# Six fetch buffers, fills on ScalarE, and one shared element ahead of the experts of layer 1

## The chip, the cores and the metric

The kernel runs on one core of a Trainium2 chip. Its time is the device time of one launch in microseconds. Three runs of the kernel before took 1576.69 to 1585.77 us, with a median of 1584.58 us. The work is written for five engines, each with its own list of instructions: TensorE (PE in the rows; PEld is its weight load), VectorE (DVE), ScalarE (ACT), GpSimd (POOL) and SyncE (SP, which here only issues DMAs). They meet at semaphores.

## The reference

Four sequences of 512 tokens with 256 features (2048 tokens) go through two layers, each a cross attention followed by a mixture of experts, with a residual sum around each. What the change touches lies in layer 1:

```
x = x + xattn1(layernorm(x), ctx)       # 16 heads of 16 features
t = layernorm(x)                        # 2048 x 256
scores = softmax(t @ gate_w.T)          # 15 experts
w, idx = top_k(scores, 3); w = w / (sum(w) + 1e-20)
h = t @ fc1_w[e].T + fc1_b[e]           # 512 wide: xh, g
y += w * ((gelu(g) * xh * geglu_mult[e]) @ fc2_w[e].T + fc2_b[e])     # for the three experts of a token
ys = (gelu(gs) * xs * s_geglu_mult) @ s_fc2_w.T + s_fc2_b             # shared part, every token, 512 wide
x = x + y + ys
```

## The kernel before, in words

The program runs in blocks, one behind the other: attention of layer 0, its experts, attention of layer 1 (`layer1`), and the experts of layer 1 with the shared part (`ffn1`). Inside a block every engine goes through its own list in the written order.

**Start of `layer1`.** The block steps through beats t from -10 on, and each engine does in beat t what the schedule names. Queries and keys are made in units of 128 features: ScalarE writes the high part of a unit (`keep_unit`, line 1652), VectorE the remainder (`remain`, line 1748), SyncE stores both to device memory (line 1538) and loads them back into the stacks QS and KS (`load_stack`, line 1553), which have four slots. Partitions 32 to 63 and 96 to 127 of a slot also hold constants, ones in KS and zeros in QS, that must be there before the first load into the slot; VA, the values with a column of ones, needs ones beside its value columns. VectorE writes all these constants with five memsets (lines 1710 to 1714) ahead of everything else it does in the block. Behind them stand, in order: two `remain` (beats -9 and -8), the values (`keep_v`, line 1762), the eight first sums of gathered rows (line 1246), the statistics (line 1723) and the normalised x (line 1739). TensorE transposes that, and ScalarE copies it out (line 1658, beat -4).

**`ffn1`, front.** The router's result is turned into 62 tiles of 128 rows, each tile for one expert. The shared part is worked in four elements of 512 tokens. An element has four input steps (TensorE line 1994, Gelu on ScalarE line 2111, gate on VectorE line 2172) and four output steps (TensorE line 2003, sum into X on VectorE line 2180). `FRONT` elements come ahead of the experts, the others behind. SyncE loads the biases B1 and B2 (lines 1928 and 1930) once the routing that used their memory is done, and VectorE waits for both before the first expert bias. GpSimd adds the shared bias to the elements: two at the start, two behind the first fetches.

**`ffn1`, expert tiles.** For tile j, GpSimd fetches 128 rows of x into a slot of XS (`fetch`, line 1963). TensorE transposes them (`turn`, 2038), ScalarE copies the result (2129), TensorE does the first product (`first`, 2047), VectorE adds the bias (2254), ScalarE does the Gelu (2148), VectorE the product of the halves (2260), TensorE transposes back (`turn_back`, 2056), ScalarE copies (2135), TensorE does the second product (`second`, 2065), VectorE adds the second bias into a slot of YS (2268), and GpSimd sends the 128 rows to the device memory yk (`send`, line 1970). XS and YS have `DEEP` slots each. TensorE's step j holds `turn(j+1)`, `first(j)`, `turn_back(j-1)`, `second(j-2)`, in this order; VectorE's step j holds the bias of j, the product of j and the YS of j-2. The first `HEAD` tiles are written out, then a loop runs with `DEEP` tiles a turn, then the rest is written out. GpSimd's list is written out in full: `DEEP` fetches, the two last shared biases, and then for each j `fetch(j + DEEP)` and `send(j)`:

```
            for j in range(TILES1):
                if j + DEEP < TILES1:
                    fetch(j + DEEP)
                send(j)
```

A fetch into a used slot waits for the transposes that read it; a send waits for its YS; the YS of a used slot waits for the send that read it (`y_sent`).

**`ffn1`, end.** When all sends have landed, SyncE loads the three rows of each token back, 16 loads of one token tile each. The list `final` orders VectorE's work: the steps of the shared elements behind, with the weighted sum of one token tile (line 2296) after each step from the second on, as long as there are any. SyncE stores each token tile when it is complete (line 1939).

Of the kernel before, what the change touches and what calls it, by code (L numbers as in the profile page):

```python
# [17 lines left out]
F32 = mybir.dt.float32  # L18
# [4 lines left out]
ALU = mybir.AluOpType  # L23
# [3 lines left out]
P = 128  # L27
# [6 lines left out]
HP = 16  # L34
# [1226 lines left out]
def layer1(nc, env, ins, ex):  # L1261
# [6 lines left out]
    with ExitStack() as ctx:  # L1268
# [231 lines left out]
        def _(sp):  # L1500
# [39 lines left out]
            def load_stack(w, n):  # L1540

                b, g = divmod(n, GPB)
                slot = n % SLOTS1
                i = units.index((w, g // 2, b))
                sp.wait_ge(stored[i % PARTS1], 16 * (i // PARTS1 + 1))
                wait(sp, s2_ready, 2 * BEATS1 * (n - SLOTS1 + 1))
                if n < SLOTS1:
                    sp.wait_ge(kones, 1)
                dst, done = ((QS, q_loaded) if w == "q" else (KS, k_loaded))
                for j in range(2):  # L1550
                    for i, part in enumerate(TERMS1[w]):
                        src = scr[w][part, n, :, :].rearrange("(a r d) t -> r d a t", r=2, d=HP)[j]
                        sp.dma_start(dst[64 * j + HP * i:64 * j + HP * (i + 1), slot, :, :].bitcast(F32), src).then_inc(done[slot], 16)
# [91 lines left out]
        @block.scalar  # L1645
        def _(act):
            def keep_unit(i):

                w, h, b = units[i]
                out = S1.full(act, ("unit", i))  # L1650
                wait(act, stored[i % PARTS1], 16 * (i // PARTS1))
                act.activation(parts[:, i % PARTS1, 0, :], out[:, 0, :], ACT.Identity, bias=bias[w][:, h:h + 1]).then_inc(hi_done, 1)

            def keep_xnt(b):
                out = S1.full(act, ("xnt", b))
                if b:
                    S1.emptied(act, ("unit", units.index(("q", 1, b - 1))))
                act.copy(XNT[:, :, :], out[:, :, :]).then_inc(S1.done(("xnt", b)), 1)

            def negate(n):  # L1660

                act.wait_ge(misc_ready, misc_at[("mt", n)] + 1)
                if n >= 2:
                    act.wait_ge(nm_loaded[n % 2], 16 * SHIFT * (n // 2))
                act.activation(NM[:, n % 2, :], MISC[0:2 * GH * TPB, 0:P], ACT.Copy, scale=-1.0).then_inc(misc_free, 1)

            def exps(s):
                n, i = divmod(s, BEATS1)
                kt, hp = pairs(i)
                at = 4 * n + kt  # L1670
                if i % 2 == 0:
                    wait(act, pv_done, at - SLICES + 1)
                for j in range(2):
                    act.wait_ge(s2_ready, 2 * s + j + 1)
                    act.activation(PT[:, at % SLICES, 2 * hp + j, :], S2[:, j, :], ACT.Exp, scale=HP ** -0.5).then_inc(exp_done, 1)  # L1675

            def keep_out(n):
                act.wait_ge(pv_done, TPB * (n + 1))
                if n >= 2:
                    act.wait_ge(misc_ready, misc_at[("ot", n - 2)] + 1)  # L1680
                act.copy(OSB[:, n % 2, :], PV[:, :]).then_inc(osb_done, 1)

            def keep_ont(b):
                out = S1.full(act, ("ont", b))
                if b:
                    S1.emptied(act, ("out", b - 1))
                act.copy(ONT[:, :, :], out[:, :, :]).then_inc(S1.done(("ont", b)), 1)

            def keep_xft(b):
                out = S1.full(act, ("xft", b))  # L1690
                act.copy(XFT[:, :, b * SEQ:(b + 1) * SEQ], out[:, :, :]).then_inc(S1.done(("xft", b)), 1)

            side = {"unit": keep_unit, "xnt": keep_xnt, "ont": keep_ont, "xft": keep_xft}

            for t in range(T0, T_END):
                s = t - LA
                if t % BEATS1 == 1 and 1 <= t // BEATS1 <= NG1:
                    negate(t // BEATS1 - 1)
                if s >= 11 and (s - 11) % BEATS1 == 0 and (s - 11) // BEATS1 < NG1:
                    keep_out((s - 11) // BEATS1)  # L1700
                if 0 <= s < NC1:
                    exps(s)
                for name, b in tasks(t):
                    if name in side:
                        side[name](b)

        @block.vector
        def _(dve):
            link = Link(dve, chain)
            dve.memset(VA[:, :, :, :, :], 1.0).then_inc(va_ones, 1)  # L1710
            dve.memset(KS[32:64, :, :, :].bitcast(F32), 1.0)
            dve.memset(KS[96:128, :, :, :].bitcast(F32), 1.0)
            dve.memset(QS[32:64, :, :, :].bitcast(F32), 0.0)
            dve.memset(QS[96:128, :, :, :].bitcast(F32), 0.0).then_inc(kones, 1)
            stats_at = []

            def stats(b, i):
# [34 lines left out]

            def keep_v(b):

                if b == 0:
                    dve.wait_ge(va_ones, 1)
                out = S1.full(dve, ("v", b))
                if b >= 2:
                    dve.wait_ge(pv_done, TPB * GPB * (b - 1))
                src = out[:, :, :].rearrange("p a (c h d) -> p (a c) h d", c=2, d=HP)  # L1760
                row = bv[:, :].rearrange("p (h d) -> p h d", d=HP).unsqueeze(1).to_broadcast([P, TPB, E_HEADS, HP])
                dve.tensor_tensor(VA[:, b % 2, :, :, 0:HP], src, row, ALU.add).then_inc(S1.done(("v", b)), 1)
# [74 lines left out]
        self.source, self.target = sb("source1", [P, TILES1], U32), sb("target1", [P, TILES1], U32)  # L1837


FRONT = 2  # L1840
HALVES = 2
CHUNKS = K1 * HALVES
TC = NT // HALVES
# [2 lines left out]
def ffn1(nc, env, ins, out):  # L1846
# [3 lines left out]
    with ExitStack() as ctx:  # L1850
# [14 lines left out]
        GE, AT = share("GE1", [P, 2, SEQ]), share("AT1", [P, JS, SEQ])  # L1865
        HB, GX, A = turns("HB1", [P, 2, 2 * FF1]), turns("GX1", [P, 2, FF1]), turns("A1", [P, 2, FF1])
        AX1, XST = turns("AX1", [P, 2, KF, P]), turns("XST1", [P, 2, KD, P])
        DEEP = 4
        XS, YS = sb("XS1", [P, DEEP, D]), sb("YS1", [P, DEEP, D])
        YK = W1[:, :, :, :].rearrange("p k e f -> p (k e f)")[:, 0:NT * K1 * D].rearrange("p (t k d) -> p t k d", t=NT, k=K1)  # L1870
        pg, pw, ta = ps("pg1", [P, 4, SEQ]), ps("pw1", [P, 2, SEQ]), ps("ta1", [P, 2, SEQ])
        H, TP, Y, TA = pg[:, 0:2, :], pg[:, 2:4, :], pw, ta
# [13 lines left out]
        yk_loaded = [sem(f"yk_loaded{t}") for t in range(NT)]  # L1886
        fetched, y_sent = env.fetched, env.y_sent
        block = ctx.enter_context(nc.Block())
        HEAD = 4
        LOOPS = (TILES1 - HEAD) // DEEP  # L1890
        LAST_YS = {c: 16 * ((TILES1 - c + DEEP - 1) // DEEP) for c in range(DEEP)}

        def steps(eng, step):

# [26 lines left out]
        @block.sync  # L1921
        def _(sp):
            for k in range(KF):
                sp.dma_start(W2[:, k, :, :], ins["fc2T"].rearrange("e (k p) d -> k p e d", p=P)[k]).then_inc(w2_loaded, 16)
            for k in range(KD):
                sp.dma_start(W1[:, k, :, :], ins["fc1T"].rearrange("e (k p) f -> k p e f", p=P)[k]).then_inc(w1_loaded, 16)
            sp.wait_ge(decoded, 1)
            sp.dma_start(B1[:, :, :], ins["fc1_b"].partition_broadcast(P)).then_inc(b1_loaded, 16)
            sp.wait_ge(expert_done, 1)
            sp.dma_start(B2[:, :, :], ins["fc2_b"].partition_broadcast(P)).then_inc(b2_loaded, 16)  # L1930

            sp.wait_ge(h_ready, TILES1)
            for c in range(DEEP):
                sp.wait_ge(y_sent[c], LAST_YS[c])
            for t in range(NT):
                sp.dma_start(YK[:, t, :, :], env.yk.rearrange("(k t p) d -> t p k d", k=K1, p=P)[t]).then_inc(yk_loaded[t], 16)
            for i, t in enumerate(finished):
                sp.wait_ge(fin, i + 1)
                sp.dma_start(out.rearrange("(t p) d -> t p d", p=P)[t], env.X[:, t, :]).then_inc(sent, 16)
            sp.wait_ge(sent, 16 * NT)  # L1940

        @block.gpsimd
        def _(pool):
# [24 lines left out]
            def send(j):  # L1968
                pool.wait_ge(y_done, j + 1)
                pool.indirect_dma_start(  # L1970
                    out=env.yk[:, :], out_offset=bass.IndirectOffsetOnAxis(ap=env.moves.target[:, j:j + 1], axis=0),
                    in_=YS[:, j % DEEP, :], in_offset=None, bounds_check=K1 * TOK - 1, oob_is_err=False,
                ).then_inc(y_sent[j % DEEP], 16)

            pool.wait_ge(env.xf_stored, 16 * BATCH)
            pool.wait_ge(decoded, 1)
# [183 lines left out]
        def _(dve):  # L2160
# [101 lines left out]
            def keep(r, c):  # L2262
                j = r * DEEP + c
                e = dve.value_load(env.expert[0:1, bass.ds(j, 1)], min_val=0, max_val=E1 - 1)  # L2264
                dve.wait_ge(y_ready, j + 1)
                if not (isinstance(r, int) and j < DEEP):
                    dve.wait_ge(y_sent[c % DEEP], 16 * (r + c // DEEP))
                dve.tensor_tensor(YS[:, c % DEEP, :], Y[:, c % 2, 0:D], B2[:, bass.ds(e, 1), :].squeeze(1), ALU.add).then_inc(y_done, 1)  # L2268

            def step(r, c):  # L2270
                j = r * DEEP + c
# [10 lines left out]
            dve.wait_ge(y_ready, TILES1)  # L2282
            for c in range(FRONT):
                dve.wait_ge(shared_done, TPB * (c + 1))
            for s in final:
                if s[0] == "in":
                    shared_gate(s[1], s[2])
# [28 lines left out]
def program(nc, ins, out):  # L2316
    env = Work()
    with ExitStack() as ctx:
# [6 lines left out]
        env.wt1, env.moves = sb("wt1", [P, K1, NT]), Moves(sb)  # L2325
        env.eps = sb("eps", [P, 1])
        env.xf_stored, env.shared_loaded = sem("xf_stored"), sem("shared_loaded")
        env.fetched, env.y_sent = ([sem(f"{n}{i}") for i in range(4)] for n in ("fetched", "y_sent"))
        env.filled_rows = sem("filled_rows")
        env.scattered_rows = [sem(f"scattered_rows{b}") for b in range(BATCH)]  # L2330
        env.gathered = [sem(f"gathered{i}") for i in range(GDEEP)]
# [59 lines left out]
```

## Time and profile before

| | |
|---|---|
| median of three runs | 1584.58 us (1576.69 to 1585.77) |
| the profiled execution | 1587.45 us, its span 1585.5 us |
| TensorE busy | 1266.1 us, 80% of the span |
| VectorE busy | 752.3 us, 47% |
| ScalarE busy | 524.1 us, 33% |
| GpSimd busy | 405.8 us, 26% |
| mean granted TensorE clock | 0.825 |
| DMA | 123.41 MB, mean 78 GB/s |

The span is the time from the first to the last instruction of the profiled execution; the execution's own time is a little longer. An engine's busy time counts its data instructions, not the waits, the register work or the issue of DMAs; a GpSimd DMA that fetches or scatters rows is counted while GpSimd works on it. The granted clock is the share of TensorE's full speed that it was allowed.

### The profile page before, as it was taken

To read this page: it belongs to the slowest core of one execution; us is meant where nothing else is said; L and a number is where in the kernel's file an instruction comes from. 1 tells how busy PE (TensorE), PEld (TensorE's weight loads), DVE (VectorE), ACT (ScalarE), POOL (GpSimd) and SP (SyncE) were. 2 spreads that over 40 slices of the span, in tenths; PEclk is the share of its full clock that TensorE was granted. 3 is DMA by queue.
4 is the path that set the end of the run, shared out by engine and by line. 5 is a ranking of instruction groups with operands and counts; after the bars stand their busy time and mean duration, and the time that the engine had idled before them with its cause. 6 is when DMAs were issued, how large, how long until landed. Compare 5 with 4: busy or idle time off the path is not lost. (4 is left out here: it accounts for less than half of the span.)

```text
span 1585.5 us, 20608 instructions
## 1 busy us (share of the span) xinstructions
PE 1266.1 (80%) x6794; PEld 806.1 (51%) x6795; DVE 752.3 (47%) x1377; ACT 524.1 (33%) x1080; POOL 405.8 (26%) x443
## 2 busy tenths in 40 slices
PE   5798982799999999536989889977967777667687
PEld 2233431799999999422435344434633333333344
DVE  5566522555556664436665656517422222222226
ACT  1374440444444443002553545452211111111110
POOL 3224345322233330121210220001333333333210
PEclk7586555899999999866987889797987777777789
DMA  3402001332222330332342311008411111111124
GB/s 96 179 17 68 4 21 42 130 110 87 88 80 90 112 97 17 103 118 71 106 124 75 96 66 49 28 1 294 183 35 36 40 36 37 43 42 42 30 76 143
DMA packets 82556, 123.41 MB, mean 78 GB/s; under 512 B 17618, under 2 KB 54953, under 8 KB 82226
## 3 DMA queue, kind: packets, MB, share of 16 engines
q1 hardware_dynamic: 72018, 94.92, 18.4%
q0 software_dynamic: 10464, 27.52, 5.4%
q8 instruction: 44, 0.72, 0.2%
q14 instruction: 30, 0.25, 0.1%
HBM read 89.06 MB, written 35.39 MB: 78 GB/s over the span
## 5 line engine op out<-in xcount | busy, mean ns | idle before, releaser
L2047 PE MATMUL pg<-W,hold 128*128 x248 | 169.5, 822 | 15.4 <-ACT hold L2129 9.3
L1771 DVE TENSOR_REDUCE M<-S 128x2 f32<-128x1024 f32 x128 | 153.9, 1221 | 52.7 <-PE S L1390 42.1
L1675 ACT ACTIVATE PT<-S 128x512 f32<-128x512 f32 x256 | 138.9, 593 | 106.4 <-PE S L1414 97.7
L2254 DVE TENSOR_TENSOR hold<-pg,B 128x512 f32<-128x512 f32 x62 | 42.9, 692 | 229.8 <-PE pg L2047 229.8
L1970 POOL DMA_INDIRECT yk<-YS,target x62 | 62.9, 1014 | 251.2 <-DVE YS L2268 224.7
L1198 DVE TENSOR_TENSOR HTm0l<-HFm,HTm0h 128x320 fp32r<-128x320 f32 x128 | 121.8, 951 | 1.0
L222 POOL TENSOR_TENSOR w12l<-stage,w12h 128x1024 fp32r<-128x1024 f32 x28 | 67.7, 2419 | 199.8 <-ACT w12h L216 199.7
L2038 PE MATMUL pg<-ident,XS 128*128 128x128 f32 x124 | 30.3, 334 | 97.9 <-DMA XS<-xf,source 97.4
L1204 DVE TENSOR_TENSOR HFm<-Um,SGm 128x320 f32<-128x320 f32 x128 | 62.4, 487 | 79.7 <-ACT SGm L1167 79.3
L1167 ACT ACTIVATE SGm<-Gm 128x320 f32<-128x320 f32 x128 | 56.0, 438 | 117.9 <-PE Um L1125 117.0
L2148 ACT ACTIVATE hold<-hold 128x256 f32<-128x256 f32 x62 | 25.8, 417 | 208.6 <-DVE hold L2254 208.6
L1427 PE MATMUL PV<-PT,VA 128*32 128x256 f32 x1024 | 89.5, 426 | 5.9 <-issue 4.1
L910 DVE TENSOR_REDUCE M<-S 128x2 f32<-128x1024 f32 x64 | 77.0, 1222 | 35.3 <-PE S L426 30.6
L1138 PE MATMUL Ym<-w3h,HTm0h 128*128 128x256 f32 x320 | 93.3, 292 | 0.0
L2047 PEld LDWEIGHTS pg<-W,hold 128*128 128x128 f32 x248 | 56.5, 252 | 71.0 <-issue 71.0
L1390 PE MATMUL S<-KS,QS 48*128 48x512 f32 x256 | 71.4, 556 | 26.3 <-DVE M L1771 9.4
L1138 PE MATMUL Ym<-w3h,HTm0l 128*128 128x256 f32 x320 | 90.4, 283 | 0.0
L1138 PE MATMUL Ym<-w3l,HTm0h 128*128 128x256 f32 x320 | 90.4, 283 | 0.0
L1125 PE MATMUL Gm<-XSTm0h,w12h 128*128 128x320 f32 x256 | 82.1, 321 | 7.5 <-DVE HFm L1204 6.2
L784 ACT ACTIVATE PT<-S 128x512 f32<-128x512 f32 x128 | 69.3, 594 | 49.6 <-PE S L448 41.8
L1414 PE MATMUL S<-QS,KS 64*128 64x512 f32 x256 | 76.8, 474 | 9.3 <-ACT PT L1675 4.9
L1125 PE MATMUL Gm<-XSTm0l,w12h 128*128 128x320 f32 x256 | 79.5, 310 | 0.0
(275 smaller groups left out, 2673.8 us busy)
## 6 DMA issues: line engine op xcount, KB each, us to landing
stage<-in_W12T SPq DMA_DIRECT2D x32, 512.0 KB
stage<-in_W3T SPq DMA_DIRECT2D x16, 512.0 KB
W<-in_fc1T SPq DMA_DIRECT2D x2, 3840.0 KB, 24.7
KS<-scrk SPq DMA_DIRECT2D x96, 64.0 KB, 2.2
QS<-scrq SPq DMA_DIRECT2D x96, 64.0 KB, 2.2
W<-yk SPq DMA_DIRECT2D x16, 384.0 KB, 7.9
xs<-zeros POOLq DMA_DIRECT2D x10, 512.0 KB, 4.6
XSm<-xs SPq DMA_DIRECT2D x8, 640.0 KB, 5.0
```

What stands on the lines that cost most here:

```text
L222: pool.tensor_tensor(ew.part(1, s, c), ew.stage[:, c % STAGES, :], ew.part(0, s, c).bitcast(F32), ALU.subtract).then_inc(ew.low_done, 1)
L784: act.activation(PT[:, at % SLICES, h + j, :], S2[:, j, :], ACT.Exp, scale=(D / H0) ** -0.5).then_inc(exp_done, 1)
L910: dve.tensor_reduce(M[:, n % 3, at:at + TPB + 1:TPB], out[:, :, :], AX.X, ALU.max).then_inc(S1.done(("max", c)), 1)
L1125: m = pe.matmul(bank[:, c % 2, 0:HALF], ew.w12[a][s][:, k, f:f + P], XST[b][:, k, half * HALF:(half + 1) * HALF], start=(k == 0 and (a, b) ...
L1138: m = pe.matmul(Y[:, (s * NTE + i) % 2, 0:D], HT[a][:, j, i * P:(i + 1) * P], ew.w3[b][s][:, j, :], start=(j == 0 and (a, b) == PASSES[0]) ...
L1198: dve.tensor_tensor(HT[1][:, j, at], HF[:, c % HFS, :], HT[0][:, j, at].bitcast(F32), ALU.subtract).then_inc(h_done, 1)
L1390: m = pe.matmul(out[:, j, :], QS[at, n % SLOTS1, hp, q * P:(q + 1) * P], KS[at, n % SLOTS1, hp, :], start=True, stop=True)
L1414: pe.matmul(S2[:, j, :], KS[at, n % SLOTS1, hp, kt * P:(kt + 1) * P], QS[at, n % SLOTS1, hp, :], start=True, stop=True).then_inc(s2_ready, 1)
L1427: m = pe.matmul(PV[VW * h:VW * (h + 1), at], VA[:, b % 2, kt, GH * g + h, :], PT[:, (4 * n + kt) % SLICES, h, at], start=(kt == 0 and part ...
L1675: act.activation(PT[:, at % SLICES, 2 * hp + j, :], S2[:, j, :], ACT.Exp, scale=HP ** -0.5).then_inc(exp_done, 1)
L1771: dve.tensor_reduce(M[:, n % 3, at:at + 2 * TPB + 1:2 * TPB], out[:, :, :], AX.X, ALU.max).then_inc(S1.done(("max", c)), 1)
L2047: m = pe.matmul(H[:, c % 2, :], XST[:, c % 2, k, :], W1[:, k, bass.ds(e, 1), :], start=(k == 0), stop=(k == KD - 1))
```

## The change

It makes three edits.

First, the constants of the stacks move to ScalarE: `fill_slot(n)` writes the constants of slot n with four instructions, slot 0 ahead of ScalarE's other work in the block, slots 1 to 3 in the beats -7, -6 and -5. A load into slot n waits for the fills up to n. On VectorE two memsets are left, one for each half of VA, and they cover the columns beside the values alone.

Second, XS has six slots instead of four (`DEEP`), and YS three instead of four (`KEEP`); the written-out head and a turn of the loop are six tiles long.

Third, `FRONT` is 1 instead of 2: one shared element comes ahead of the experts and three behind. VectorE waits once for all shared biases before the elements behind.

```diff
-                    sp.wait_ge(kones, 1)
+                    sp.wait_ge(kones, 4 * (n + 1))
...
+            def fill_slot(n):
+
+                for buf, value in ((KS, 1.0), (QS, 0.0)):
+                    for r in (32, 96):
+                        act.activation(buf[r:r + 32, n, :, :], env.ones[r:r + 32, 0:1].unsqueeze(2).to_broadcast([32, 2, SEQ]),
+                                       ACT.Copy, scale=value).then_inc(kones, 1)
+
+            fill_slot(0)
+
             for t in range(T0, T_END):
...
+                if t in (-7, -6, -5):
+                    fill_slot(t + 8)
                 for name, b in tasks(t):
...
-            dve.memset(VA[:, :, :, :, :], 1.0).then_inc(va_ones, 1)
-            dve.memset(KS[32:64, :, :, :].bitcast(F32), 1.0)
-            dve.memset(KS[96:128, :, :, :].bitcast(F32), 1.0)
-            dve.memset(QS[32:64, :, :, :].bitcast(F32), 0.0)
-            dve.memset(QS[96:128, :, :, :].bitcast(F32), 0.0).then_inc(kones, 1)
+            for i in range(2):
+                dve.memset(VA[:, i, :, :, HP:VW], 1.0).then_inc(va_ones, 1)
...
-                if b == 0:
-                    dve.wait_ge(va_ones, 1)
+                if b < 2:
+                    dve.wait_ge(va_ones, b + 1)
...
-FRONT = 2
+FRONT = 1
...
-        DEEP = 4
-        XS, YS = sb("XS1", [P, DEEP, D]), sb("YS1", [P, DEEP, D])
+        DEEP, KEEP = 6, 3
+        XS, YS = sb("XS1", [P, DEEP, D]), sb("YS1", [P, KEEP, D])
...
-        HEAD = 4
+        HEAD = DEEP
...
-            for c in range(DEEP):
+            for c in range(KEEP):
                 sp.wait_ge(y_sent[c], LAST_YS[c])
...
-                    in_=YS[:, j % DEEP, :], in_offset=None, bounds_check=K1 * TOK - 1, oob_is_err=False,
-                ).then_inc(y_sent[j % DEEP], 16)
+                    in_=YS[:, j % KEEP, :], in_offset=None, bounds_check=K1 * TOK - 1, oob_is_err=False,
+                ).then_inc(y_sent[j % KEEP], 16)
...
-                if not (isinstance(r, int) and j < DEEP):
-                    dve.wait_ge(y_sent[c % DEEP], 16 * (r + c // DEEP))
-                dve.tensor_tensor(YS[:, c % DEEP, :], Y[:, c % 2, 0:D], B2[:, bass.ds(e, 1), :].squeeze(1), ALU.add).then_inc(y_done, 1)
+                if not (isinstance(r, int) and j < KEEP):
+                    dve.wait_ge(y_sent[c % KEEP], 16 * (r * (DEEP // KEEP) + c // KEEP))
+                dve.tensor_tensor(YS[:, c % KEEP, :], Y[:, c % 2, 0:D], B2[:, bass.ds(e, 1), :].squeeze(1), ALU.add).then_inc(y_done, 1)
...
+            dve.wait_ge(biased, BATCH)
             for s in final:
```

The semaphores of XS and YS become six and three, and `LAST_YS` counts with `KEEP`.

## Rows read from the trace of the kernel before

**Rows 1.** The page, chain that ended last, shares of the span by line.
```profile
PE pg L2047 7%; DMA XS<-xf,source 5%; PE pg L1994 3%; POOL yk L1970 2%; PE pw L2003 1%; DVE hold L2254 1%; PE pg L2038 1%; DVE YS L2268 1%; ACT hold L2148 1%; DVEq L2264 1%; PE pw L2065 1%; PE ta L2010 1%; DVE X L2296 0%; ACT hold L2129 0%; DVE hold L2260 0%
```
**Rows 2.** Windows: stretch, length, busy (instructions) PE PEld DVE ACT POOL, clock, DMA, GB/s.
```profile
712.00:1056.00 344.00, 298.92 (x1876) 140.50 (x1876) 205.91 (x275) 167.21 (x310) 42.31 (x76) 0.85 0.24 72
1149.00:1160.00 11.00, 9.27 (x34) 4.83 (x32) 5.18 (x10) 3.26 (x10) 1.86 (x2) 1.00 0.04 14
1160.00:1530.00 370.00, 258.67 (x696) 137.40 (x696) 89.53 (x175) 59.69 (x174) 114.14 (x115) 0.77 0.12 37
```
**Rows 3.** Chain in order of time (start, us, what): first, last of 30 fetches.
```profile
1159.17 3.36 DMA XS<-xf,source
...
1189.18 3.79 PE pg L2047 x4
...
1516.19 3.85 DMA XS<-xf,source
```
**Rows 4.** Timeline (start, us, engine, line, operation [idle before <-releaser]): one fetch.
```profile
1208.40 0.42 DVE L2268 TENSOR_TENSOR YS<-pw,B 128x256 f32<-128x256 f32 x1 [0.43 <-PE pw L2065]
...
1209.63 1.01 POOL L1970 DMA_INDIRECT yk<-YS,target  x1 [7.45 <-DVE YS L2268]
...
1210.95 0.98 POOL L1963 DMA_INDIRECT XS<-xf,source  x1 [0.30 <-issue]
...
1213.87 0.43 PE L2038 MATMUL pg<-ident,XS 128*128 128x128 f32 x2 [2.91 <-DMA XS<-xf,source]
```
**Rows 5.** Timeline: tiles 2 and 3 at the loop's head, and tile 61.
```profile
1152.54 1.98 PE L2047 MATMUL pg<-W,hold 128*128 x4 [0.35 <-DVE hold L2254]
...
1154.67 0.69 DVE L2254 TENSOR_TENSOR hold<-pg,B 128x512 f32<-128x512 f32 x1 [1.25 <-PE pg L2047]
...
1155.66 1.88 PE L2047 MATMUL pg<-W,hold 128*128 x4
...
1527.77 0.69 DVE L2254 TENSOR_TENSOR hold<-pg,B 128x512 f32<-128x512 f32 x1 [0.49 <-PE pg L2047]
```
**Rows 6.** Timeline: GpSimd with two sends ready at once.
```profile
1501.80 1.02 POOL L1970 DMA_INDIRECT yk<-YS,target  x1 [10.14 <-issue]
...
1504.41 1.02 POOL L1970 DMA_INDIRECT yk<-YS,target  x1 [0.30 <-issue]
```
**Rows 7.** By line, issue to landing: fetches (line 1963), then gathers (line 1235).
```profile
DMA to landing us min/median/max: 2.7/2.8/11.9
...
DMA to landing us min/median/max: 2.7/3.3/4.1
```
**Rows 8.** Timeline: start of layer 1.
```profile
656.12 3.47 DVE L1710 MEMSET VA<- 128x4096 f32 x1 [5.44 <-PEq L2306]
...
664.93 0.69 ACT L1652 ACTIVATE parts<-S,bk 128x512 fp32r<-128x512 f32 x1 [27.61 <-issue]
...
673.58 3.47 DVE L1714 MEMSET QS<- 32x4096 f32 x1 [0.89 <-issue]
...
677.08 0.75 DVE L1748 SCALAR_TENSOR_TENSOR parts<-S,bk,parts 128x512 fp32r<-128x512 f32 x1
...
695.67 1.01 ACT L1658 COPY XNT<-S 128x1024 f32<-128x1024 f32 x1 [28.34 <-PE S L1377]
```
**Rows 9.** Line 1930, the load of B2; then the timeline, bias of tile 0.
```profile
L1930 SPq DMA_DIRECT2D B<-in_fc_b x1: 340/340/340, 1128.6 to 1128.6; - x1
...
DMA to landing us min/median/max: 16.3/16.3/16.3
...
1149.88 0.69 DVE L2254 TENSOR_TENSOR hold<-pg,B 128x512 f32<-128x512 f32 x1 [3.33 <-PE pg L2047]
```
**Rows 10.** Timeline: output steps of the two last shared elements, and VectorE's last work.
```profile
1548.64 7.17 PE L2003 MATMUL pw<-s,hold 128*128 128x256 f32 x32 [1.56 <-DVE hold L2172]
...
1571.11 7.17 PE L2003 MATMUL pw<-s,hold 128*128 128x256 f32 x32 [1.56 <-DVE hold L2172]
...
1581.80 1.52 DVE L2296 SCALAR_TENSOR_TENSOR X<-W,wt,X 128x256 f32<-128x256 f32 x3 [0.16 <-DVE X L2296]
```

More of the change, by code:

```diff
@@ L1888, in ffn1 @@
         block = ctx.enter_context(nc.Block())
-        HEAD = 4
+        HEAD = DEEP
         LOOPS = (TILES1 - HEAD) // DEEP
-        LAST_YS = {c: 16 * ((TILES1 - c + DEEP - 1) // DEEP) for c in range(DEEP)}
+        LAST_YS = {c: 16 * ((TILES1 - c + KEEP - 1) // KEEP) for c in range(KEEP)}
         def steps(eng, step):
@@ L2327, in program @@
         env.xf_stored, env.shared_loaded = sem("xf_stored"), sem("shared_loaded")
-        env.fetched, env.y_sent = ([sem(f"{n}{i}") for i in range(4)] for n in ("fetched", "y_sent"))
+        env.fetched, env.y_sent = ([sem(f"{n}{i}") for i in range(m)] for n, m in (("fetched", 6), ("y_sent", 3)))
         env.filled_rows = sem("filled_rows")
```

## The prediction

> **What bounds the kernel now.** I read the chain that ended last first: its largest entries are the expert matmuls of line 2047 (7% of the span) and the transfer that fetches an expert tile's rows, XS<-xf (5%); the loop over the 62 tiles of layer 1 is where the chain runs through a DMA [rows 1]. The windows come next: from 1160 to 1530 us TensorE is busy 258.67 of 370 us at a granted clock of 0.77, while for the first three unhindered tiles, 1149 to 1160, the clock is 1.00 [rows 2]. Two faults are visible: TensorE idles, and afterwards runs at the lower level (1.2 GHz): four matmuls of line 2047 take 3.79 us [rows 3] where they take 1.98 undisturbed [rows 5]. In order of time the chain meets a fetch 30 times, from 1159.17 to 1516.19: 29 intervals of 12.31 us, one for every second tile [rows 3].
>
> The timeline shows why. The add that fills YS(j) ends at 1208.82; GpSimd issues the send at 1209.63 and behind it, at 1210.95, the next fetch; its tile is transposed at 1213.87, after 2.91 us of idle TensorE [rows 4]. In GpSimd's list fetch(j+4) stands ahead of send(j), so fetch(j+5) waits behind send(j), hence for the output of tile j. TensorE makes that output in step j+2 and wants tile j+5 at the start of step j+4: only one step lies between, so each trip of about 5.05 us plus one step of work covers two tiles.
>
> **The loop, with six fetch slots.** Now fetch(j+7) stands behind send(j), and tile j+7 is wanted at the start of step j+6: the same trip covers four tiles. If nothing in the trip became shorter it would allow 12.31 / 4 = 3.08 us a tile. Next in line is TensorE itself: line 2047 starts at 1152.54 and 1155.66, so a tile at the full clock takes 3.12 us [rows 5]. GpSimd issues a send and a fetch a tile; with both ready, send follows send from 1501.80 to 1504.41, 2.61 us [rows 6], so it keeps up with half a microsecond to spare. A fetch lands in 2.8 us (median) [rows 7]. The trip from YS has three steps now, 9.4 us, for 5.05; even if it landed as late as the slowest of the gathers, which were issued closer together (4.1 us) [rows 7], 3 us remain. So the fetch goes off the path, TensorE loses its idle time and with it the low clock.
>
> I take 3.15 us: 3.12 plus a little for the loop's branch, which now comes every sixth tile and lay under a stall before. Below 3.08 I see nothing; upward the bound is 3.67 (3.12 at a clock of 0.85, the attention stage's [rows 2]).
> From the bias of tile 2 (1154.67) to that of tile 61 (1527.77) there are 59 steps in 373.1 us [rows 5]; 59 x 3.15 = 185.9: **-187.2** (ends -191 and -157).
>
> Three YS buffers instead of four: the add of tile j waits for send j-3, issued three steps (9.4 us) before. Even at 1.01 us of issue and the gathers' slowest landing, 4.1 [rows 4, 7], it is long done: zero. If it came late, VectorE's next bias would stand behind it, and TensorE behind that.
>
> **The start of layer 1.** VectorE begins at 656.12 with five memsets, 3.47 us each and 0.9 apart, the last from 673.58; its first real work, the low part of k, starts at 677.08, though ScalarE began the high part it needs at 664.93 [rows 8]. What stays on VectorE is two memsets of 1024 elements a partition, a quarter of 4096 each: at 0.9 us each (at most 3.47, if elements with gaps cost like the whole) they end by 664.9 at worst. So the low part starts with ScalarE's 664.93 + 0.69 = 665.6 or just after, and the chain behind it (value rows, gathered adds, statistics, transposes, all queued in order on VectorE) moves up by 677.08 - 665.75 = **-11.3** (ends 0 and -14; the far end if the value matmuls, no longer behind an idle stretch, run at the higher clock).
> The fills go to ScalarE: four instructions of 1024 elements a slot. The nearest row is its copy of 128x1024, 1.01 us [rows 8]. Slot 0 takes 4.1 us at the start, done by about 660.5, before the 664.93 at which ScalarE had work. The other twelve (12.5 us) come right after the second high part, about 667.4 to 680; the transposed x that ScalarE copies next is due at 695.67 - 11.3 = 684.4 [rows 8]: 4 us of cover. At 1.5 us each they would cost about 1 us. On SyncE only the loads of a slot wait for its own fill; the first comes after the store of the parts, near 669, the second later still: zero.
>
> **The moved shared element.** In front, its matmuls, gates and adds lie beside a transfer: B2 is issued at 1128.6 and lands 16.3 us later, at 1144.9, and the first bias waits for it; today that bias comes at 1149.88 [rows 9]. So without the element only 5 us can be had. Two more early fetches share the DMA engines, and TensorE, idle while it waits, starts at the low clock: I take **-3** (ends 0 and -5). Behind, a whole element is added: the output parts of two elements start 22.47 us apart (1548.64, 1571.11) [rows 10]. But with 24 steps for 16 output rows the last element carries no row sums, which today stretch the end from 1571.11 to 1583.32, 12.2 us; alone its outputs take 7.17 us and an add with its wait, 7.9. That returns 4.3: **+18.2** (ends +15 and +22.5). GpSimd's last two bias sums now stand behind six fetches instead of four, some 2.5 us later; the new wait for them comes 190 us after: zero.
>
> **Sum.** -187.2 - 11.3 - 3 + 18.2 = -183.3. The span of 1585.5 becomes 1402.2, the execution of 1587.45 becomes 1404.1. That execution is 2.9 above the median of 1584.58, so a median of 1401 to 1404: **1402**.
>
> **Rivals.**
> First, *the clock swings in the loop*. For it: the attention stage, with many short waits, is granted 0.85 [rows 2]. Against: the three unhindered tiles are granted 1.00 with the same order of work. At 0.85 a tile takes 3.67: 59 x 0.52 = 31 more, 1433. The Trainium skill's page "TensorE: Matmul & The Clock Gate", section "A second HAM failure mode: psum-queue depth-cycling", says that short idles between groups of matmuls, with PSUM buffers cycled each iteration, can make the clock go to and fro; by that rule this loop, which does so, would give some of its gain back, anywhere between 3.12 and 6.24 us a tile.
>
> Second, *a queue eats part of the lead*: landings grow, or GpSimd, 2.61 of 3.12 busy, falls behind and fetches land one step late. Then the trip covers three tiles, 12.31 / 3 = 4.10 us: 59 x 0.95 = 56 more, 1458. For it: the longest fetch took 11.9 us [rows 7]; against: the median is 2.8 with a send just ahead of it.
>
> Third, *the lower clock stays through the loop*, the tail at full clock: twice 3.12 is 6.24 us a tile, 368.2 for 373.1. With the other terms -1, about 1584: the change would buy nothing.
>
> Fourth, **slower**: the lower clock stays from the first expert tile to the end. The loop gains those 5 us, and TensorE's work in the three elements behind, at most 22.47 each, doubles: 67 more, 1651. The point from which the sign turns: a tile of 6.26 us, since the other terms sum to +3.9 and 59 steps have 373.1 now. For it speaks only that the loop today spends much of its time at that level; against, that each low stretch follows an idle one.
>
> **Chances.** Forecast 0.74 (its own range 1388 to 1418), clock swings 0.11, lead eaten 0.07, loop stays low 0.04, low to the end 0.04. Range 1386 to 1436: the lower end has the loop at 3.08, the start's far end and the runs' spread (1576.69 to 1585.77); the upper takes in 3.67 a tile. Faster by over 1% (15.8 us, about what a measurement of this kernel can tell from no change): 0.92; within 1%: 0.04; slower: 0.04.
>
> **What would show it.** In the loop: XS<-xf gone from the chain, biases 3.1 to 3.2 us apart, granted clock near 1.00, GpSimd waiting shortly for YS at each send. At the start: VectorE's first low part near 666 instead of 677.08. Behind: three elements 22.5 us apart, an add of the shared output as VectorE's last work. I am wrong if TensorE still idles before the transposes, if the four matmuls of line 2047 still take 3.8 us, or if ScalarE's fills run into its copy of the transposed x.

## The result, and the profile after

The changed kernel takes **1395.53 us** (median of ten runs, 1392.24 to 1404.03), the kernel before beside it 1580.34 (ten runs, 1575.81 to 1585.77): a ratio of 0.8839, with a 95% interval of 0.8814 to 0.8863. Forecast were 1402 and a range of 1386 to 1436. The profiled execution took 1398.79 us, with a span of 1397.1; the granted clock is 0.861 over the span, where it was 0.825.

The page's chain that ended last, first by engine, then by line (shares of the span), now has no fetch and no send among its entries; in the kernel before, XS<-xf had 5% and yk 2% [rows 1]:

```profile
PE 19%; DVE 3%; DMA 1%; issue 1%; ACT 0%; DVEq 0%; POOL 0%; ACTq 0%
PE pg L2055 8%; PE pw L2073 4%; PE pg L2002 3%; PE pw L2011 2%; DMA B<-in_fc_b 1%; PE ta L2064 1%; PE pg L2046 1%; PE ta L2018 1%; DVE hold L2262 0%; DVE B L2197 0%; DVE B L108 0%; DVE B L124 0%; DVE hold L2180 0%; ACT hold L2119 0%; DVE B L110 0%
```

Line 2055 is line 2047 of before: the file grew by eight lines ahead of it. The only DMA left in the chain is the load of the biases, B2, ahead of the loop.

The windows of the kernel after (stretch, length, busy time with instructions in brackets of PE, PEld, DVE, ACT, POOL, then granted clock, DMA share, GB/s) show, in this order, the attention stage of layer 1 from its first row maximum to its last, the stretch from the routing to the first fetch, and the loop from the bias of tile 2 to that of tile 61:

```profile
703.93:1011.20 307.27, 265.20 (x1692) 123.43 (x1690) 203.32 (x270) 149.83 (x276) 41.72 (x74) 0.86 0.27 79
1055.69:1107.98 52.29, 41.11 (x166) 28.49 (x166) 38.49 (x118) 16.40 (x36) 11.12 (x8) 0.79 0.64 227
1131.72:1321.36 189.64, 186.88 (x708) 111.11 (x707) 90.95 (x177) 55.85 (x176) 113.34 (x113) 1.00 0.24 72
```

The loop took 373.1 us at a clock of 0.77 [rows 2, 5]; now TensorE is busy for 186.88 of 189.64 us, at 1.00. The chain in order of time (start, us, what) is a file of matmuls there. Its first and last steps in the loop, with the load in front and the elements behind:

```profile
1108.70 17.14 DMA B<-in_fc_b
...
1129.60 1.97 PE pg L2055 x4
1131.79 0.87 PE pw L2073 x4
1132.87 1.72 PE pg L2055 x4
...
1305.53 1.96 PE pg L2055 x4
1307.63 0.70 DVE hold L2262
1308.93 0.38 ACT hold L2137
1309.30 2.14 issue
...
1326.68 13.99 PE pg L2002 x32
...
1342.21 7.17 PE pw L2011 x32
1349.38 13.75 PE pg L2002 x32
...
1364.74 7.17 PE pw L2011 x32
1371.91 13.75 PE pg L2002 x32
...
1387.21 7.19 PE pw L2011 x32
1394.42 0.43 DVE X L2188
```

The four matmuls of line 2055 take 1.72 to 1.98 us in this chain, all through the loop, where they took up to 3.79 after a fetch [rows 3]. One piece stands out, 2.14 us of "issue" near tile 59; the section on the prediction returns to it. Behind the loop three shared elements follow 22.5 us apart, and the last work is an add of the shared output, no longer the row sums [rows 10].

Where the time went, in the two profiled executions (us, from one mark to the next):

| stretch | before | after | difference | forecast |
|---|---|---|---|---|
| up to the first gather of layer 1 | 655.95 | 659.69 | +3.7 | 0 |
| to the first row maximum | 56.96 | 44.24 | -12.7 | -11.3 |
| to the last row maximum (attention) | 319.49 | 307.27 | -12.2 | 0 |
| to the copy of the routing (line 108) | 46.33 | 44.49 | -1.8 | 0 |
| to the first fetch | 49.16 | 52.29 | +3.1 | 0 |
| to the bias of tile 0 | 21.99 | 18.97 | -3.0 | -3 |
| bias of tile 0 to that of tile 2 | 4.79 | 4.77 | 0 | 0 |
| to the bias of tile 61 | 373.10 | 189.64 | -183.5 | -187.2 |
| to the first shared element behind | 5.33 | 5.32 | 0 | 0 |
| to the last work of VectorE | 50.22 | 68.17 | +17.9 | +18.2 |

The end follows 2.2 us later in both. The differences sum to -188.4, the difference of the spans; the medians differ by 184.8, since the profiled execution of before, 1587.45, is 7.1 above the median of the ten runs and that of after 3.3.

### The profile page after: what moved, and what is told of

Read it like the earlier page. It is cut to its first block and busy times, and to the rows that moved or that the text cites. A ratio compares the mean times of both kernels' runs of the same rounds, so it can differ in the third digit from the quotient of the medians.

```text
span 1397.1 us, 20545 instructions
## 1 busy us (share of the span) xinstructions
PE 1186.6 (85%) x6794; PEld 774.7 (55%) x6795; DVE 736.6 (53%) x1374; ACT 536.8 (38%) x1096; POOL 405.7 (29%) x443
## 5 line engine op out<-in xcount | busy, mean ns | idle before, releaser
L2055 PE MATMUL pg<-W,hold 128*128 x248 | 123.0, 619 | 2.7 <-issue 1.3
L1125 PE MATMUL Gm<-XSTm0h,w12l 128*128 128x320 f32 x256 | 79.6, 311 | 0.0
L1125 PE MATMUL Um<-XSTm0h,w12l 128*128 128x320 f32 x256 | 79.5, 310 | 0.0
L1125 PE MATMUL Um<-XSTm0h,w12h 128*128 128x320 f32 x256 | 79.4, 310 | 0.0
```

The lines of the kernel that those rows point to most:

```text
L1125: m = pe.matmul(bank[:, c % 2, 0:HALF], ew.w12[a][s][:, k, f:f + P], XST[b][:, k, half * HALF:(half + 1) * HALF], start=(k == 0 and (a, b) ...
L2055: m = pe.matmul(H[:, c % 2, :], XST[:, c % 2, k, :], W1[:, k, bass.ds(e, 1), :], start=(k == 0), stop=(k == KD - 1))
```

## The experiments

### The edits one at a time

Four kernels separate the three edits. The first is the kernel before with nothing but the fills on ScalarE:

```diff
-            dve.memset(VA[:, :, :, :, :], 1.0).then_inc(va_ones, 1)
...
+            fill_slot(0)
...
+                if t in (-7, -6, -5):
+                    fill_slot(t + 8)
...
+            for i in range(2):
+                dve.memset(VA[:, i, :, :, HP:VW], 1.0).then_inc(va_ones, 1)
```

> The kernel before with the fills on ScalarE alone. Theory A (only the start moves: VectorE's first low part comes 11 to 13 us earlier after the block's first gather, and nothing else changes): 12 us under the kernel before, about 1568; the stretch from VectorE's first row maximum to its last keeps a length that goes with the granted clock, 307 to 320 us. Rival B (the fills also shorten the attention behind the start, as the 12 us between the two profiles there suggest): 24 us under, about 1556, with that stretch near 307 at whatever clock.

Measured: 1566.24 us against 1579.83, a ratio of 0.9932 (0.9905 to 0.9958), so -13.6 us. The start, from the first gather to the first row maximum, took 43.69 us for 56.96; the attention stage 310.93.

The second is the kernel before with six fetch slots and three output slots:

```diff
-        DEEP = 4
-        XS, YS = sb("XS1", [P, DEEP, D]), sb("YS1", [P, DEEP, D])
+        DEEP, KEEP = 6, 3
+        XS, YS = sb("XS1", [P, DEEP, D]), sb("YS1", [P, KEEP, D])
```

> The kernel before with six fetch slots and three YS slots alone, two shared elements in front. Theory A (the fetch leaves the path, a tile takes 3.21 us): 183 us under the kernel before, about 1397, biases 3.1 us apart with one of 3.5 a turn of the loop. Rival B (part of the loop's gain came from the earlier start or from the moved element): 150 to 170 us under.

Measured: 1395.55 us, ratio 0.8836 (0.8815 to 0.8856), -184.3 us. The loop took 189.68 us; the start stayed at 57.00 and the tail at 50.26. This edit alone is as fast as the whole change.

The third moves the shared element alone (`FRONT = 1`, with the wait for the row sums):

```diff
-FRONT = 2
+FRONT = 1
...
+            dve.wait_ge(biased, BATCH)
```

> The kernel before with one shared element in front and three behind alone. Theory A (in front the element lies beside the load of B2 and saves 3 us; behind it costs 18): 15 us over the kernel before, about 1595, slower. Rival B (the element fills time behind the experts in which row loads are awaited): within 5 us of the kernel before.

Measured: 1596.32 us, ratio 1.0109 (1.0088 to 1.0131), +16.5 us. The stretch from the first fetch to the first bias fell to 18.71 us, the tail rose to 68.17, and the loop took 375.14. The windows of this kernel hold one more answer, the attention stage:

```profile
713.03:1021.24 308.21, 264.85 (x1692) 123.30 (x1690) 203.28 (x270) 149.86 (x276) 41.85 (x74) 0.87 0.27 79
```

It is 308.21 us with the fills still on VectorE, so the 12 us of this stage in the changed kernel do not need the fills.

The fourth has the fills and the slots, and two elements in front:

```diff
-FRONT = 1
+FRONT = 2
```

(against the changed kernel)

> Fills and buffers, two shared elements in front: the changed kernel without its third edit. Theory A (the third edit costs 15 us, also beside the other two): about 1380, 15 under the changed kernel and faster than both. Rival B (with the short loop the third edit is neutral): about 1395.

Measured: **1383.21 us**, ratio 0.8762 (0.8743 to 0.8780). Without the third edit the kernel is 12.3 us faster than the changed one: the tail is back at 50.22, the first bias again 22.02 us after the first fetch.

The single edits sum to -13.6 - 184.3 + 16.5 = -181.4 us, against -184.8 for all three: they hardly touch one another. The part that pays is the lead of the fetches; the moved element costs 12.3 us beside the other two edits and 16.5 alone.

### Is it the number of slots, or the order in GpSimd's list?

`DEEP` sets two things at once: the slots of XS, and the place of a fetch in GpSimd's list (`fetch(j + DEEP)` ahead of `send(j)`). Two kernels keep the six slots and reorder the list. In the first the send of a tile stands ahead of its fetch, so that the next fetch waits one tile longer; it is the second rival, built on purpose:

```diff
                 if j + DEEP < TILES1:
                     fetch(j + DEEP)
-                send(j)
...
+                send(j)
                 if j + DEEP < TILES1:
                     fetch(j + DEEP)
```

> The changed kernel with GpSimd's list turned: send(j) ahead of fetch(j+6), so that fetch(j+6) stands behind send(j). The six slots stay. Theory A (the number of tiles that one trip from YS to the next fetch covers is set by this order, not by the slots): the trip covers three tiles instead of four, 12.3 / 3 = 4.1 us a tile where the clock falls in the waits, 59 x 0.9 = 53 over the changed kernel, about 1449; if three short steps at the full clock still hide the trip (three steps are 9.4 us, the trip and one step 8.2), no change, 1396. Rival B (six slots alone decide): 1396 here and in the next one too.

Measured: 1426.24 us (two runs, 1420.85 and 1431.63), ratio 0.9036 (0.8998 to 0.9074), between the two times expected, 1449 and 1396. The loop took 213.5 us, **3.62 us a tile**: slower than with the lead of the changed kernel, but well under the 4.10 that the prediction gave for a trip over three tiles. The windows of this kernel over its loop show the clock still at 1.00:

```profile
1140.68:1354.21 213.53, 192.24 (x708) 109.78 (x707) 91.03 (x178) 57.03 (x176) 113.40 (x114) 1.00 0.21 64
```

TensorE's waits in 205 us of that loop (engine, tile and line, what ended the wait, us in total, times, longest):

```profile
PE pg L2055 <- ACT hold L2137: 9.4, 15, 0.8
PE pg L2055 <- issue: 6.9, 18, 0.7
PE pg L2046 <- DMA XS<-xf,source: 4.6, 10, 0.8
```

Only the third is put down to a fetch, yet most of the others follow one. In TensorE's list the product of a tile (line 2055) stands behind the transposes of the next tile (line 2046). Where these start within 3.2 us of their fetch's issue, 21 times among tiles 5 to 60, the product comes 0.96 us after them on average; in the changed kernel, its one late tile left out, after 0.32. One such place in the timeline of TensorE:

```profile
1227.73 0.44 PE L2046 MATMUL pg<-ident,XS 128*128 128x128 f32 x2 [0.53 <-DMA XS<-xf,source]
1228.87 1.98 PE L2055 MATMUL pg<-W,hold 128*128 x4 [0.70 <-issue]
```

By the program the product needs nothing of that next tile, so ScalarE's copy, named among the waits above, is not what it waits for; what holds it is not shown.

The fetches come just in time or a little late, and the tiles run at the pace of the trip: three tiles at 3.62 are 10.86 us, for 12.31 before. In the trace of this kernel (tiles 8 to 49) 5.3 us pass from the transposes of tile j+3 to the end of the add that fills YS(j), and 5.5 us from there to the transposes of tile j+6. In the kernel before, where TensorE waits for the fetch, the two parts are 7.5 and 5.0 us. So it is TensorE's part that became shorter, whose matmuls no longer run at the lower clock: the four of line 2055 alone give 3.79 - 1.98 = 1.81 us back [rows 3, 5]. The 8.2 us that were expected for the trip and one step left out that the output's add ends well behind TensorE's step; with 10.86 three steps of 3.12 do not hide them.

The second kernel takes one tile of lead more away, all six slots still there:

```diff
-                if j + DEEP < TILES1:
-                    fetch(j + DEEP)
                 send(j)
+                if j >= 1 and j - 1 + DEEP < TILES1:
+                    fetch(j - 1 + DEEP)
```

> The changed kernel with each fetch one send later still: fetch(j+5) stands behind send(j), as in the kernel before, though there are six slots. Theory A (the order decides): TensorE waits for a fetch at every second tile again, the clock falls, 6.3 us a tile, 59 x 3.1 = 183 over the changed kernel, about 1579. Rival B (the slots decide): about 1396.

Measured: 1571.89 us, ratio 0.9927 (0.9892 to 0.9963). The loop took 355.3 us, 6.02 a tile, with long and short intervals in turn as in the kernel before. Its windows over the loop:

```profile
1139.46:1494.76 355.30, 254.11 (x708) 135.62 (x707) 90.92 (x178) 60.35 (x176) 113.30 (x114) 0.79 0.13 39
```

The wait of TensorE for fetches in 170 us of that loop (columns as in the table of waits above):

```profile
PE pg L2046 <- DMA XS<-xf,source: 43.8, 14, 3.4
```

With six slots but the old lead almost the whole gain is gone, and the clock falls to 0.79 with the waits; why the loop is still 17.8 us shorter than before stays open. What the change bought is the place of a fetch in GpSimd's list.

Whether that place needs the two more slots is not shown: no run has four slots with the list reordered. The program and a trace speak against the need. With four slots fetch(j+7) would reuse the slot of tile j+3, whose transposes stand in TensorE's step j+2, ahead of the output of tile j that send(j) waits for. In the changed kernel, tile 56's transposes and the add that fills YS(53) (start, us, engine, line, operation):

```profile
1298.80 0.38 PE L2046 MATMUL pg<-ident,XS 128*128 128x128 f32 x2
...
1303.50 0.42 DVE L2276 TENSOR_TENSOR YS<-pw,B 128x256 f32<-128x256 f32 x1 [0.49 <-issue]
```

The slot would be free more than 4 us before send(53) may go, and fetch 60 stands behind that send. So the lead might have been had with the list alone.

### The loop's own branch

The biases of the changed kernel are 3.12 us apart (median), but each sixth, where the loop turns, is some 3.54 and the one after it some 3.25. The last kernel keeps fills and slots, has two elements in front, and writes the tile loop out on the three engines that loop, TensorE, ScalarE and VectorE (`HEAD` and `LOOPS` go with it):

```diff
-            for c in range(HEAD):
-                step(0, c)
-            with eng.Fori(1, 1 + LOOPS) as r:
-                for c in range(DEEP):
-                    step(r, c)
-            for j in range(HEAD + DEEP * LOOPS, TILES1):
+            for j in range(TILES1):
```

> Fills, buffers, two elements in front, and the tile loop written out on TensorE, ScalarE and VectorE: no turn of a loop. Theory A (the 0.55 us that every sixth bias comes late, and 0.1 us a tile, are the loop's branch and its register work): 3.03 us a tile instead of 3.22, 59 x 0.19 = 11 under the kernel with fills and buffers, about 1372. Rival B (the longer list costs as much in loading instructions): about 1383 or more, with single gaps of a microsecond and more between biases. Rival C (VectorE's own chain from bias to bias, not the branch, sets 3.1): about 1378.

Measured: **1375.54 us** (six runs, 1371.43 to 1387.58), ratio 0.8727 (0.8692 to 0.8763): the fastest of all, 20 us under the changed kernel. Its loop, by the windows of its trace:

```profile
1134.50:1318.22 183.72, 181.35 (x708) 110.22 (x707) 90.90 (x178) 57.50 (x176) 113.29 (x113) 1.00 0.25 75
```

That is 3.11 us a tile, 7.3 us less than the 191.00 of the kernel with fills, slots and loop; the median interval is 3.02, the one that the written-out head of the loop has in the changed kernel too. The late bias of every sixth tile is gone, and so is the tenth of a microsecond of every tile inside the loop, so both belong to the loop; that the tenth is register work is likely but was not tested by itself. The whole runs say the same less sharply: 7.7 us between the medians of the two kernels, with intervals that overlap a little. Five single intervals of 3.9 to 4.4 us remain (tiles 16, 25, 29, 39 and 59); what causes the first four was not settled.

## Why the prediction held, and where it did not

**The loop** was the right mechanism: the fetch left the chain, TensorE's idle time went, and the low clock with it. In 185 us of the changed kernel's loop TensorE waited for these things (columns as above):

```profile
PE pg L2055 <- issue: 1.0, 5, 0.2
PE pg L2046 <- DMA XS<-xf,source: 0.7, 1, 0.7
PE pg L2055 <- ACT hold L2137: 0.6, 1, 0.6
```

The size was off by 3.7 us: 3.214 us a tile for the forecast 3.15. The term mis-sized is the branch, for which 0.03 a tile, 1.8 us in all, was taken. One turn costs 3.54 + 3.25 - 2 x 3.12 = 0.55 us, nine turns 4.9; one late fetch adds 1.6, and the other tiles, those outside the loop above all, give about 1 us back.

That 3.12 fitted was luck. The prediction read it as the pace of TensorE at the full clock, from one interval of the head [rows 5]. The head of the changed kernel and the kernel without a loop show 3.02; the loop's tiles come out at 3.12 because the loop itself adds 0.1. Nor was 3.08 a lower bound: it divided a trip with matmuls at the lower clock.

The late fetch stands in the timeline (start, us, engine, line, operation, idle before and its releaser; GpSimd's sends and fetches, and as the last row TensorE's transposes of the late tile):

```profile
1301.65 1.01 POOL L1978 DMA_INDIRECT yk<-YS,target  x1 [1.47 <-DVE YS L2276]
1302.97 0.97 POOL L1971 DMA_INDIRECT XS<-xf,source  x1 [0.31 <-issue]
1307.25 1.01 POOL L1978 DMA_INDIRECT yk<-YS,target  x1 [3.30 <-DVE YS L2276]
1308.57 0.97 POOL L1971 DMA_INDIRECT XS<-xf,source  x1 [0.30 <-issue]
1309.85 1.02 POOL L1978 DMA_INDIRECT yk<-YS,target  x1 [0.30 <-issue]
...
1312.32 0.44 PE L2046 MATMUL pg<-ident,XS 128*128 128x128 f32 x2 [0.73 <-DMA XS<-xf,source]
```

Sends come some 3.1 us apart, then GpSimd is 5.6 us without one, and afterwards two follow at its limit of 2.6. The fetch at 1308.57, of tile 60, is late by that gap; TensorE waits 0.73 us for it at 1312.32 and 0.6 more ahead of the product behind, and the interval to the bias of tile 59 is 4.77 us. The margin that the prediction left is thus real, and just used up once. It is smaller than worked out: the add that fills YS ends some 1.6 us into TensorE's next step, so the three steps of 9.4 us leave 7.8, and with 5.05 for the trip 2.8, where the prediction had 3 even at a slow landing of 4.1.

The gap goes with the place in GpSimd's list. In all nine profiles it lies behind 113 fetches and sends of these tiles, whatever the tile, the time or the loop. The send at 1307.25 goes 3.3 us after the end of the add it waits for, 1303.92, where 0.8 is usual; in the kernel before it is send 54, at 1501.80 [rows 6], 3.4 us after its add (most of the 10.14 us of idle time there is the usual wait for the output); the kernel without a loop has 3.05, and where the send goes first it is fetch 59 that starts 1.6 us later than usual. Its cause stays open.

**The three output slots** cost nothing, as forecast: no send is among the things that VectorE waited for in the loop.

**The start of layer 1** gained 12.7 us, 13.3 in the kernel with the fills alone, for 11.3 forecast. This timeline of the changed kernel answers [rows 8]:

```profile
668.60 0.69 ACT L1652 ACTIVATE parts<-S,bk 128x512 fp32r<-128x512 f32 x1 [5.36 <-issue]
...
669.40 0.75 DVE L1756 SCALAR_TENSOR_TENSOR parts<-S,bk,parts 128x512 fp32r<-128x512 f32 x1 [8.19 <-issue]
...
670.30 3.69 PE L1367 MATMUL S<-wv,ctxT 128*128 128x256 f32 x16
...
671.02 2.13 ACT L1699 ACTIVATE KS<-ones 32x1024 fp32r<-32x1024 f32 x2
...
681.79 2.13 ACT L1699 ACTIVATE QS<-ones 32x1024 fp32r<-32x1024 f32 x2
...
686.14 1.01 ACT L1658 COPY XNT<-S 128x1024 f32<-128x1024 f32 x1 [2.22 <-PE S L1377]
```

VectorE's low part follows ScalarE's high part by 0.80 us, as worked out. The rest of the gain is the far end that the prediction kept for the range: the value matmuls of line 1367 run right behind other matmuls and take 3.69 us. In the kernel before they stood behind an idle stretch and took 5.54:

```profile
677.98 5.54 PE L1367 MATMUL S<-wv,ctxT 128*128 128x256 f32 x16 [11.37 <-DVE parts L1748]
```

A fill takes 1.07 us (2.13 for two) for an estimated 1.01, and the last ends 2.22 us before the copy of the transposed x, not 4. Counted from the first gather, the fills end as worked out, within 0.2 us; it is the copy that comes 2 us earlier than worked out. The cover held, but with half the room.

**The moved element** gave -3.0 in front and +17.9 behind, for -3 and +18.2. B2 is still what the first bias waits for: issued at 1108.70, landed 17.14 us later, where it took 16.3 [rows 9].

**What the sum had no term for.** The attention stage was 12.2 us shorter in the profiled execution, with the same instructions. One stretch of it in the kernel before, by its windows (133 matmuls):

```profile
847.50:873.50 26.00, 24.62 (x133) 14.63 (x133) 12.98 (x18) 9.23 (x17) 3.85 (x7) 0.67 0.23 69
```

The same stretch in the kernel after, with the same 133 matmuls:

```profile
839.30:861.20 21.90, 20.14 (x133) 11.54 (x133) 12.94 (x18) 9.23 (x17) 3.83 (x7) 0.84 0.29 82
```

VectorE's and ScalarE's work takes the same time; TensorE's busy time follows the clock, 0.67 or 0.84. Over the profiles the stage takes 307 to 320 us in no relation to the edits: 319.49 before, 308.21 with the moved element alone, 312.35 with the slots alone. The changed kernel and the two with GpSimd's list reordered even have the same program up to the end of this stage, and take 307.27, 319.65 and 319.34 us. So this isn't a gain of the change, though a comparison of two profiles would book it as one. In the same way the stretch from the routing to the first fetch takes either some 49 or some 52 us, with none of the edits behind it. In this pair of profiles such shares sum to -7.2 (+3.7, -12.2, -1.8, +3.1). Without them the profiles differ by 181.2, the single edits sum to 181.4, and the forecast had 183.3: the loop fell 3.7 short of its term, the start exceeded its own by 1.4 to 2. The medians differ by 184.8; that this comes nearer to the forecast is no merit of it.

**The rivals.** The clock did not swing in the loop: 1.00 in the windows, and no group of four matmuls in the chain above 1.98 us. The Trainium skill's page "TensorE: Matmul & The Clock Gate", section "A second HAM failure mode: psum-queue depth-cycling", describes a kernel in which short idles between groups of matmuls, with PSUM buffers cycled each iteration, made the clock go to and fro. This loop cycles its buffers every 3.2 us with TensorE idle for 2.8 of 189.64 us, and its trace does not show that; the kernel that sends first, with 21 us of short idles in 213.53, keeps 1.00 as well. The second rival is a true mechanism, as the reordered list shows, but its price was mis-sized: 12.31 / 3 = 4.10 us a tile took over a trip with matmuls at the lower clock, and 3.62 was measured. The lower clock in the loop or to the end was seen in no run with the long lead.

## What to carry to other kernels

A queue that carries both loads and stores sets the lead of a load by what stands ahead of it in the list; here six buffers with the old order gave back almost the whole gain. Write down which result the load's place waits for, and count the steps from there to its use. When that took away the idle time of TensorE, the clock came back too (0.77 to 1.00), so price the new rhythm with the durations of unhindered tiles, the trip included. Test a combined edit in its parts: here two parts gave all the gain and the third took 12 us of it.

## What the runs showed of the hardware

- The granted clock of one and the same stretch of work differed between executions (0.67 and 0.84 above); a stage of 310 us moved by up to 12 us, also between kernels whose program is the same up to its end. The traces show no cause.
- A loop over tiles on three engines cost 0.55 us for each turn and about 0.1 us for each tile inside it (3.12 for 3.02), with TensorE at its full clock and hardly idle for data (0.7 us); only here, with the stalls gone, did that become visible.
- With two indirect transfers each 3.2 us, at 72 GB/s in all, four matmuls of line 2055 kept to the 1.72 to 1.98 us that they take undisturbed.
- A fetch that came late cost TensorE more than the wait for it: the product behind the late transposes started 0.96 us after them on average, for 0.32 (the kernel that sends first, and the changed one). The trace shows no cause.
- GpSimd stood still for 1.6 to 2.6 us more than usual at one place of its list, ahead of the 114th of the 124 fetches and sends, in all nine profiles. The trace shows no cause.
